# Accumulating DMAs of the expert stage: the wait for earlier chunks taken from a planned count

## What was changed

The counter of landed DMAs becomes two, one for even turns and one for odd turns. The plan computes for each chunk, and for each of the two counters, the count of all DMAs issued before it; where the chunk isn't its expert's first (nor one that is left over) the number is replaced by 1. GpSimd reads the two numbers from SBUF ahead of each chunk and waits for them once, before the chunk's first DMA; the first two turns use constants. VectorE and ScalarE, before they reuse a turn's buffers, wait on the counter of that turn's parity. The plan has four more steps on VectorE and GpSimd four more iotas.

```diff
+                    for p in range(2):
+                        turns_of = issued[:, p, :].rearrange("p (k s h) -> p k s h", s=2, h=PAIR)
+                        for s in range(2):
+                            own = 16 * CU if s == p else 0
+                            pool.iota(turns_of[:, :, s, :], [[16 * CU * PAIR, ADD_BLOCKS], [own, PAIR]],
+                                      base=16 * CU * PAIR if s > p else 0, channel_multiplier=0,
+                                      allow_small_or_imprecise_dtypes=True).then_inc(plan_consts, 1)
...
+            next_step(16, dve.tensor_tensor(starts_expert, iota_c, before, ALU.is_equal))
+            next_step(17, dve.scalar_tensor_tensor(starts_expert, owners, float(EXPERTS), starts_expert, ALU.is_ge, ALU.max))
+            next_step(18, dve.tensor_tensor(issued[:, :, 0:CHUNKS], issued[:, :, 0:CHUNKS],
+                                            starts_expert.unsqueeze(1).to_broadcast([P, 2, CHUNKS]), ALU.mult))
+            next_step(19, dve.tensor_scalar(t.adds_i[:, :, :], issued[:, :, 0:CHUNKS], 1.0, None, ALU.max))
...
-        added = sem("added")
+        added = [sem(f"added{i}") for i in range(2)]
...
             def turn(c, s):
                 for h in range(PAIR):
-                    waits_apart(pool, add_passed, (token_ready, c * PAIR + h + 1))
+                    if isinstance(c, int) and c < 2:
+                        before = [c * TU * 16, 0]
+                        before[s] = h * CU * 16
+                    else:
+                        before = [pool.value_load(t.adds_i[0:1, i, bass.ds(c * PAIR + h, 1)], min_val=1,
+                                                  max_val=CHUNKS * CU * 16) for i in range(2)]
+                    waits_apart(pool, add_passed, (token_ready, c * PAIR + h + 1), (added[0], before[0]),
+                                (added[1], before[1]))
                     for u in range(CU):
-                        waits_apart(pool, add_passed, (y_ready, c * TU + h * CU + u + 1),
-                                    (added, (c * PAIR + h) * CU * 16))
+                        waits_apart(pool, add_passed, (y_ready, c * TU + h * CU + u + 1))
                         pool.indirect_dma_start(
                             A["out"], bass.IndirectOffsetOnAxis(ap=token[:, s, h, u:u + 1].bitcast(U32), axis=0),
-                            y[:, s, h, u, :], None, bounds_check=OUT_ROWS - 1, compute_op=ALU.add).then_inc(added, 16)
+                            y[:, s, h, u, :], None, bounds_check=OUT_ROWS - 1, compute_op=ALU.add).then_inc(added[s], 16)
             turns(pool, turn)
-            pool.wait_ge(added, CHUNKS * CU * 16)
+            pool.wait_ge(added[0], (TURNS + 1) // 2 * TU * 16)
+            pool.wait_ge(added[1], TURNS // 2 * TU * 16)
...
-                            at_least(act, added, (c - 1) * TU * 16)
+                            at_least(act, added[s], half(c, s) * TU * 16)
...
-                at_least(dve, added, (c - 1) * TU * 16)
+                at_least(dve, added[s], half(c, s) * TU * 16)
                 dve.tensor_copy(token[:, s, :, :], rows[:, s, :, :, C_TOKEN]).then_inc(token_ready, PAIR)
```

More of the change, by code:

```diff
@@ L206, in attend_stage @@
         taken = [RAWS * KF * FEAT]
+        ADD_BLOCKS = -(-CHUNKS // (2 * PAIR))
         def piece(pattern, **sizes):
@@ L222, in attend_stage @@
         iota_m = piece("m", m=LISTS)
+        starts_expert = piece("c", c=CHUNKS)
+        issued = piece("s c", s=2, c=4 * ADD_BLOCKS)
         ends_i = ends_f.bitcast(I32)
@@ L1194, in _ @@
             dve.wait_ge(route, HALVES * ROUTES)
-            dve.wait_ge(plan_consts, 3)
+            dve.wait_ge(plan_consts, 7)
             next_step(1, dve.tensor_copy(ends, base[:, :]))
@@ L1211, in _ @@
             next_step(15, dve.tensor_reduce(before, passed, AX.X, ALU.add))
[L1212 to L1217, removed]
+            next_step(16, dve.tensor_tensor(starts_expert, iota_c, before, ALU.is_equal))
[3 more added lines that the diff above has]
+            next_step(19, dve.tensor_scalar(t.adds_i[:, :, :], issued[:, :, 0:CHUNKS], 1.0, None, ALU.max))
+            next_step(20, dve.tensor_tensor(offset, iota_c, before, ALU.subtract))
+            next_step(21, dve.tensor_scalar(offset, offset, float(CHUNK), None, ALU.mult))
+            next_step(22, dve.scalar_tensor_tensor(first_row, owners, float(STRIDE), offset, ALU.mult, ALU.add))
+            next_step(23, dve.tensor_scalar(first_row, first_row, float(IDLE), None, ALU.min))
+            next_step(24, dve.tensor_scalar(t.owner[:, :], owners, float(EXPERTS - 1), None, ALU.min))
+            next_step(25, dve.tensor_copy(t.base_i[:, :], first_row))
             dve.tensor_copy(t.owner_i[:, :], t.owner[:, :]).then_inc(plan_ready, 1)
@@ L1528, in build @@
         k.base_i = sb("base_i", [P, CHUNKS], I32)
+        k.adds_i = sb("adds_i", [P, 2, CHUNKS], I32)
         k.bytes = sb("bytes", [P, 4 * (ROWS_SIZE + Y_SIZE)], U8)
```

## The program it belongs to

```python
x = x + gnn(layernorm(x), adj, W, a)            # 8 x 2048 tokens, 256 features
f = layernorm(x)                                # routed feed-forward, 6 experts, top 2
rh = relu(f @ router_w1 + router_b1)
top_w, top_i = top_k(softmax(rh @ router_w2 + router_b2), 2)
w = softmax(top_w)
h1 = relu(f @ expert_w1[e] + expert_b1[e]); h2 = relu(h1 @ expert_w2[e] + expert_b2[e])
out_e = h2 @ expert_w3[e] + expert_b3[e]        # per expert e
x = x + sum_over_the_two_chosen(out_e * w)
```

## The kernel as it stood

| what | value |
|---|---|
| time, median of 3 runs | 2027.64 us (2025.58 to 2030.32) |
| time of the profiled execution | 2027.49 us, its span 2025.8 us |
| TensorE busy | 1754.6 us, 87% of the span |
| VectorE busy | 1493.6 us, 74% |
| ScalarE busy | 1302.4 us, 64% |
| GpSimd busy | 848.8 us, 42% |
| TensorE busy from 1246 to 1284 us | 37.64 of 38 us, granted clock 1.00 |
| TensorE busy from 1284 to 1980 us | 637.99 of 696 us, granted clock 0.97 |
| accumulating DMA issues | 280, of 1678 ns each on average on GpSimd |

### Profiler output for the unedited kernel

How to read it: one execution, slowest core, us unless ns; L and a number is a source line. 1 busy time by engine, 2 the same in 40 slices (tenths; PEclk the granted TensorE clock), 3 DMA queues, 4 the chain that set the end, 5 groups by cost and what they waited for, 6 DMA issues and landing times. The chain is left out here.

```text
span 2025.8 us, 30278 instructions
## 1 busy us (share of the span) xinstructions
PE 1754.6 (87%) x8828; PEld 1429.4 (71%) x8829; DVE 1493.6 (74%) x3360; ACT 1302.4 (64%) x2142; POOL 848.8 (42%) x572
## 2 busy tenths in 40 slices
PE   3999999999999999999999625999999898899893
PEld 3767777777777777777777414877777787787772
DVE  4898788788887887887888544766766676676672
ACT  3358576676674775766766623877767676677672
POOL 0000054144323522541444342566665666666565
PEclk9999999999999999999999757999999999999997
DMA  7632334234225334342322433555555555555544
GB/s 265 212 118 78 99 120 133 69 128 144 92 92 154 97 98 130 115 141 66 118 74 84 157 139 114 111 93 111 89 92 109 91 90 105 97 90 107 94 68 49
DMA packets 156874, 224.56 MB, mean 111 GB/s; under 512 B 14448, under 2 KB 131824, under 8 KB 156784
## 3 DMA queue, kind: packets, MB, share of 16 engines
q1 hardware_dynamic: 103936, 151.85, 23.4%
q0 software_dynamic: 52848, 71.61, 20.5%
HBM read 131.53 MB, written 91.87 MB: 110 GB/s over the span
## 5 line engine op out<-in xcount | busy, mean ns | idle before, releaser
L532 PE MATMUL acc<-arena 128*128 128x512 f32 x3072 | 797.1, 410 | 86.1 <-DVE arena L832 85.8
L532 PEld LDWEIGHTS acc<-arena 128*128 128x128 f32 x3072 | 576.7, 192 | 251.8 <-DVE arena L832 107.2
L1334 POOL DMA_INDIRECT out<-bytes,token x280 | 470.0, 1678 | 310.6 <-DMA out<-bytes,token 156.1
L492 POOL DMA_INDIRECT lists<-xrow,pos x256 | 363.0, 1418 | 431.4 <-DVE logits L946 166.2
L667 ACT ACTIVATE arena<-q,faint 128x1024 fp32r<-128x1024 f32 x256 | 293.3, 1146 | 144.3 <-DVE q L825 143.8
L832 DVE SCALAR_TENSOR_TENSOR arena<-q,faint,arena 128x1024 fp32r<-128x1024 f32 x256 | 326.3, 1275 | 0.0
L825 DVE SCALAR_TENSOR_TENSOR q<-r_row,bent,bytes 128x1024 f32<-128x1024 f32 x256 | 325.2, 1271 | 0.0
L1414 ACT ACTIVATE relu<-ps_a,bias 128x512 f32<-128x512 f32 x280 | 193.0, 689 | 147.1 <-DVE a_lo L1484 73.4
L1484 DVE TENSOR_TENSOR a_lo<-relu,a_hi 128x512 fp32r<-128x512 f32 x280 | 191.2, 692 | 100.4 <-ACT a_hi L1416 86.0
L1416 ACT ACTIVATE a_hi<-ps_a,bias 128x512 fp32r<-128x512 f32 x280 | 192.0, 686 | 0.0
L1379 PE MATMUL ps_y<-arena,a_hi 128*128 x1120 | 185.4, 287 | 0.0
(11 more groups left out here) (166 smaller groups left out, 2506.9 us busy)
## 6 DMA issues: line engine op xcount, KB each, us to landing
bytes<-lists SPq DMA_DIRECT2D x70, 520.0 KB, 4.3
xbuf<-x SPq DMA_DIRECT2D x56, 512.0 KB, 3.9
xres<-x SPq DMA_DIRECT2D x32, 512.0 KB, 5.4
xrow<-adjT SPq DMA_DIRECT2D x32, 512.0 KB, 4.7
out<-xres SPq DMA_DIRECT2D x32, 512.0 KB, 3.0
xT_tok<-xT SPq DMA_DIRECT2D x56, 256.0 KB, 3.6
r_row<-row_terms SPq DMA_DIRECT2D x16, 512.0 KB, 4.5
bytes<-L_ffn_expert_w SPq DMA_DIRECT2D x18, 256.0 KB, 5.7
```

The source lines that it names most:

```text
L492: pool.indirect_dma_start(A["lists"], bass.IndirectOffsetOnAxis(ap=pos[:, g % 2, u, k:k + 1].bitcast(U32), axis=0), xrow[:, g % 2, u, :], ...
L532: done = pe.matmul(acc[a][:, :], gs[:, s, cols], ps[:, n % PRING, ins], start=(s == 0 and i == 0), stop=(s == SLOTS - 1 and i == 2), skip_ ...
L1334: pool.indirect_dma_start(A["out"], bass.IndirectOffsetOnAxis(ap=token[:, s, h, u:u + 1].bitcast(U32), axis=0), y[:, s, h, u, :], None, bo ...
```

## Measured

The kernel now needs 4.6% less time.

| | before | after |
|---|---|---|
| time, median (range) | 2027.16 us, 4 runs (2025.58 to 2030.32) | 1933.74 us, 4 runs (1929.17 to 1938.51) |
| span of the profiled execution | 2025.8 us | 1933.9 us |
| first VectorE copy of token numbers | 1246.1 us | 1244.5 us |
| last one (34 turns later) | 1980.3 us | 1896.7 us |
| one turn between them | 21.60 us | 19.18 us |

The ratio of the times is 0.9544, 95% interval 0.9527 to 0.9562: 93.4 us less. The spans differ by 91.9 us, and the table splits that: 1.6 us ahead of the stage, 82.0 us in 34 turns (734.2 - 652.2), 8.3 us behind the last copy.

The account below looks back on a forecast made before the run. GpSimd's chain of issues and landing waits was taken to bound the expert stage. 78 us from 34 turns plus 2 to 11 us at the end, less 1 us and 2 us, made about 82 us less: 1945 us, range 1930 to 1970.

Parts of the forecast that it names:

- the landing wait ahead of every chunk: Expert stage, GpSimd: about 3 us after a chunk's four issues, removed from all but experts' first and left-over chunks.
- GpSimd's pace, not the place of VectorE's wait: Expert stage: VectorE waits for GpSimd's chain, 90.4 us in 32 waits, so turns run at GpSimd's pace, 21.6 us each.
- The turn afterwards: Expert stage: GpSimd needs 15.8 us plus small register loads; TensorE limits turns at 19.3 us, saving 78 us over 34 turns.
- What turns at experts' borders, slower issues and the granted clock give back: Expert stage: border turns, slower issues beside a denser VectorE and a clock not always full give back 2 us.
- The end (2 to 11 us): Behind VectorE's last result: GpSimd's 24 us of remaining issuing shrink to 13 to 22 us, a gain of 2 to 11 us.
- The longer plan (1 us back): In the plan: the change gives back about 1 us.
- The strongest way to the other side, costly register loads: GpSimd's turn: loads and register waits cost over 1.4 us a load; at 1.6 us, 2047 us. Chance of slower overall 0.03.

## Afterwards

### Why the prediction came out as it did

The prediction said that GpSimd's chain of issues and landings sets the pace of the expert stage (21.4 us of 21.6 us a turn), that without the landing waits a turn would fall to about 19.3 us, and that the time would be 1945 us. Measured were 1933.74 us, 93.4 us less and not 82. Of the 11 us in between, roughly 6 lie in the turns (82.0 us less, where 78 had been forecast and 2 of them taken back), about 2 at the end, and about 3 ahead of the stage, where 1 us had been given back and the profile shows 1.6 us gained.

**The main cause** is the landing wait ahead of every chunk. GpSimd issues a chunk's four DMAs at a step of about 2.0 us, and then stood some 3.1 us until the last had landed; two chunks fill 21.4 us of a 21.6 us turn. With the whole changed kernel left as it is, but every chunk marked as its expert's first, the kernel took 2027.56 us beside 2023.07 us for the kernel before. With the change, GpSimd's gap between the two chunks of a turn is 0.30 us, VectorE's waits for landings fall from 90.4 to 1.3 us, and the turn is 19.18 us.

**GpSimd's pace, not the place of VectorE's wait:** right. With VectorE's wait moved behind the work that TensorE needs, and GpSimd's waits as before, the kernel took 2028.97 us beside 2023.07 us; ScalarE and VectorE waited for landings instead, 61.2 and 52.6 us.

**The turn afterwards:** right, and slightly better than said. The floor was read as 19.3 us, from the first turn of the kernel before, which waited for nothing; measured were 19.18 us. That makes 82.0 us in 34 turns where 78 us were forecast. TensorE became the limit: 610.3 us busy in 615 us.

**What turns at experts' borders, slower issues and the granted clock give back (2 us), a term put too high:** about 1 us was given back, all of it in the first four turns, which took 1.3 us more than four of the later ones (19.14 us each); VectorE waited once more for a landing, 1.3 us. At one chunk GpSimd stood for 6.69 us (until 1522.5 us) though the turn's results had been there since 1512.6 us, and yet the turns around it took 19.1 and 19.2 us. The clock went the other way: it had been 0.97 in the stage, since it dropped from 2.4 to 1.2 GHz for a stretch after some stalls of TensorE, and is 1.00 now. TensorE's busy time fell by 28 us between the two windows, about 21 us of it by the clock. That gain was in the forecast only because the floor came from a turn at full clock, not because it had been reasoned: this much of it was luck.

**The end (2 to 11 us):** right, 8.3 us from the last token copy to the end of the span, 9.8 us as GpSimd's distance from VectorE's last result. The last chunk keeps its wait, as said.

**The longer plan (1 us back):** it ends 1.7 us later (1204.87 against 1203.14 us), but the stage began 1.6 us earlier. In the four profiles in which VectorE copies the token numbers at the same place, the stage's first copy came at 1238.8 to 1246.1 us, so a microsecond here is below what can be told.

**The strongest way to the other side, costly register loads:** it didn't come. Inside a turn the gap between two chunks, where two loads and the waits stand, was 0.30 us, the same as between two DMAs of a chunk. Only with every chunk waiting did the additions show, by 4.5 us in all (2027.56 against 2023.07 us), not told apart between loads, plan and counters.

**How close the threshold is:** with one landing wait a turn the kernel took 1951.77 us against 2023.07 us for the kernel before. That wait was 4.0 us, which put GpSimd's turn at 19.2 us, just on the limit; a sum with the 3.0 us of the old waits had given 18.8 us and a time of 1934 to 1940 us. So a landing wait measured behind four issues should not be carried over to eight. Whether the DMAs still under way or the denser issuing made it longer, no run tells.

### What to carry to other kernels

Where an engine issues DMAs in groups and waits for each group's landing, add up its cycle (issues plus landing) and compare it with the cycle of the whole loop; at 21.4 of 21.6 us it is the limit, though its busy share was only 42% of the span and 62% of the stage (431.78 of 696 us). Then ask of each wait which data it really orders: only chunks of different experts can name the same row, so all waits between chunks of one expert ordered nothing. Moving a wait elsewhere brought nothing while the cycle itself was the limit (2028.97 against 2023.07 us). Taking half of the waits away brought 71.3 of about 93 us; for the whole gain the cycle would have to stay clearly below the next engine's.

What must stay is a wait between accumulating DMAs that may touch the same row. The Trainium skill, DMA: Bandwidth & Descriptors, Rules for kernel authors, says why: an accumulate reads and later writes its destination, and another write that lands in between is lost. No run here tried it without.

### What the runs showed of the hardware

- A stall of 2.05 us on TensorE was followed by a stretch at 1.2 GHz, pairs of 128x512 matmuls at 1.05 us in place of 0.63 us; one of 2.27 us was followed by none. Over the stage of the kernel before, TensorE's busy time was 28 us longer beside 53 us more of idling, about 21 of the 28 us by the granted clock of 0.97. So on average the stalls cost about half again as much as their own length.
- The wait from the end of an issue until the next chunk's first issue had a median of 3.1 us behind four indirect accumulating DMAs in a row (128 rows of 1 KB each; 3.3 us in the changed kernel with every chunk waiting), and of 4.0 us where all turns but a few had eight in a row. The Trainium skill, DMA: Bandwidth & Descriptors, Anatomy of one DMA, gives about 2.0 us of fixed cost for one DMA issued by GpSimd, most of it until the write is confirmed; here the wait was longer in both cases, and the measurement decides.
- The two register loads from SBUF ahead of each chunk left no trace in GpSimd's gap of 0.30 us, as long as no landing wait stood there.
